# First pair's rows and units fetched under the last mixed head, and second buffers for the experts' down units, in a one-core mixer and mixture-of-experts kernel

**Profiler page.** How to read it: one execution, slowest core, us unless ns; L and a number is a source line. 1 busy time by engine, 2 the same in 40 slices (tenths; PEclk the granted TensorE clock), 3 DMA queues, 4 the chain that set the end, 5 groups by cost and what they waited for, 6 DMA issues and landing times.

```text
span 13067.2 us, 199937 instructions
## 1 busy us (share of the span) xinstructions
PE 12853.3 (98%) x58200; PEld 10686.0 (82%) x58201; DVE 6366.4 (49%) x7627; ACT 3504.4 (27%) x4781; POOL 7205.9 (55%) x7206
## 2 busy tenths in 40 slices
PE   9999998999999999999999999999999999999999
PEld 7888887888788888888888888888778788888888
DVE  6888887777533333343333433333443433333366
ACT  4444443333212212221212211222222211211132
POOL 6688875120256656665656655666656655655500
PEclk9999999999999999999999999999999999999999
DMA  4544444343445545565545654555665644544554
GB/s 150 157 124 120 117 127 106 83 118 84 104 97 116 116 97 116 116 142 106 133 97 116 138 114 97 133 128 140 147 147 116 167 97 97 110 97 97 105 161 156
DMA packets 1080150, 1564.13 MB, mean 120 GB/s; under 512 B 176581, under 2 KB 590017, under 8 KB 1079938
## 3 DMA queue, kind: packets, MB, share of 16 engines
q0 software_dynamic: 318112, 587.24, 25.7%
q1 hardware_dynamic: 370866, 689.25, 17.3%
q10 hardware_dynamic: 390960, 284.86, 8.1%
HBM read 995.67 MB, written 590.68 MB: 121 GB/s over the span
## 4 chain that ended last, share of the span: by engine, by line
PE 78%; issue 1%; DMA 1%; DVE 1%; ACT 1%; ACTq 0%; DVEq 0%; POOL 0%; POOLq 0%; SPq 0%
PE gps L1982 22%; PE ups L1982 22%; PE yps L1982 22%; PE xt L1946 6%; PE gps L1946 4%; PE hp L1946 4%; DMA hsd<-sig 1%; DVE wlo L1627 0%; DMA raw<-in_w_gu_dram 0%; DVEq L1137 0%; DMA xg<-xnd,xidx 0%; DMA hz<-hsd 0%; DVE xl L1627 0%; ACT whi L1492 0%; ACT whi L1497 0%
## 5 line engine op out<-in xcount | busy, mean ns | idle before, releaser
L1337 POOL DMA_INDIRECT x2d<-yrow,yidx x1086 | 1927.0, 1774 | 2554.6 <-DVE yrow L1836 2114.2
L1319 POOL DMA_INDIRECT xg<-xnd,xidx x2172 | 2186.6, 1007 | 989.4 <-issue 532.1
L1847 DVE TENSOR_TENSOR hp<-sig,ups 128x512 f32<-128x512 f32 x543 | 378.0, 696 | 3442.3 <-ACT sig L1543 2130.3
L1982 PE MATMUL gps<-whi,xh 128*128 128x512 f32 x4344 | 1692.7, 390 | 49.8 <-DVE xl L1627 43.1
L1982 PE MATMUL ups<-whi,xh 128*128 128x512 f32 x4344 | 1691.7, 389 | 0.0
L1982 PE MATMUL ups<-wlo,xh 128*128 128x512 f32 x4344 | 1691.5, 389 | 0.0
L1982 PE MATMUL gps<-wlo,xh 128*128 128x512 f32 x4344 | 1691.5, 389 | 0.0
L1982 PE MATMUL gps<-whi,xl 128*128 128x512 f32 x4344 | 1691.5, 389 | 0.0
L1982 PE MATMUL ups<-whi,xl 128*128 128x512 f32 x4344 | 1691.4, 389 | 0.0
L1982 PE MATMUL yps<-whi,xh 128*128 128x512 f32 x4344 | 1345.8, 391 | 46.3 <-DVE xl L1627 46.3
L1982 PE MATMUL yps<-wlo,xh 128*128 128x512 f32 x4344 | 1343.1, 390 | 0.0
(11 more groups left out here) (253 smaller groups left out, 24149.5 us busy)
## 6 DMA issues: line engine op xcount, KB each, us to landing
hsd<-sig ACTq DMA_DIRECT2D x2172, 64.0 KB
hz<-hsd ACTq DMA_DIRECT2D x543, 256.0 KB
raw<-in_w_gu_dram SPq DMA_DIRECT2D x128, 1024.0 KB
xg<-xnd SPq DMA_DIRECT2D x512, 128.0 KB
kT<-in_ctx_dram SPq DMA_DIRECT2D x64, 704.0 KB, 8.6
xg<-xnd,xidx POOLq DMA_INDIRECT x2172
xnd<-xn SPq DMA_DIRECT2D x65, 512.0 KB, 4.2
xin<-in_x_dram SPq DMA_DIRECT2D x64, 512.0 KB
```

Source lines behind the costliest of these rows:

```text
L1319: pool.indirect_dma_start(out=xg[:, i, q, :], out_offset=None, in_=quarter_rows, in_offset=bass.IndirectOffsetOnAxis(ap=xidx[i][:, q:q + 1 ...
L1337: pool.indirect_dma_start(out=half_rows, in_=yrow[:, i, a * 512:(a + 1) * 512], in_offset=None, out_offset=bass.IndirectOffsetOnAxis(ap=yi ...
L1847: dve.tensor_tensor(hp, hb, ups, ALU.mult).then_inc(h_done, 1)
L1982: ins = pe.matmul(ps, rows, w[:, i, :], start=first and n == 0, stop=last_one and n == 2)
```

**Old kernel.**

| what | value |
|---|---|
| time, median of 3 runs | 13044.12 us (13040.3 to 13050.17) |
| the profiled execution's own time | 13069.08 us |
| its span | 13067.2 us |
| TensorE busy (PE) | 12853.3 us, 98% |
| VectorE / ScalarE / GpSimd busy | 49% / 27% / 55% |
| mean granted TensorE clock | 0.993 of full speed |

**Computes.**

```python
# mixer: 64 heads of 8 channels
kv  = einsum('bhil,bhjl->bijhl', ctx, ctx)
out = causal_conv(kv, ssm_kernel) + kv * D
x   = x + einsum('bijhl,bhil->bjhl', out, layernorm(x))
# feed forward: H = 1024, E = 32 experts, I = 512, shared SI = 1024
h = layernorm(x).reshape(-1, 1024)                    # 8192 rows
scores = sigmoid(h @ router_w)
# 4 of 8 groups, then the best 8 experts of each row; weights scaled to sum 2.5
routed = sum over the 8 experts e of w_e * (silu(h @ w_gate[e]) * (h @ w_up[e])) @ w_down[e]
shared = (silu(h @ sw_gate) * (h @ sw_up)) @ sw_down
x = x + routed + shared
```

**Patch.** Four things are changed together.

- The buffers of the first gate pair (its two row tiles xg, units B21 and B11 in raw, and the split of B21) now lie in the memory of the even heads' buffers. Their loads start in step 66 of the mixer, when head 62 has been convolved, and B21 is split at the mixer's end.
- In the last block of the mixer the routing steps of an earlier group of rows move behind the sums of the last head on VectorE.
- The down units get four buffers of their own, two for each of two experts in turn. The down units of expert e now wait for the split of those of e-2, no longer e-1, and the buffer of a turn is read from a table by a register load.
- Around the first tile (and the last) the order on ScalarE and VectorE changes: splits of expert 0 and the first rows come earlier, and the product that frees a bank for the first tile comes ahead of a split.

```diff
+            def load_first_pair():                      # SyncE, in mix
+                sp.wait_ge(y_mm, GROUPS * (HEADS - 1))
+                sp.wait_ge(y4_mm, HEADS - 1)
+                sp.dma_start(early["raw"][0][:, :, :], shared_unit(0, U_21)).then_inc(early["u_ld"][0], 16)
+                for i in range(2):
+                    sp.wait_ge(xn_st[i], 16)
+                    load_tile(sp, xnd, early["xg"], i, i, early["s_ld"])
+                sp.dma_start(early["raw"][1][:, :, :], shared_unit(0, U_11)).then_inc(early["u_ld"][1], 16)
...
+                if isinstance(s.block, int) and 8 * s.block + s.u == HEADS + 2:
+                    load_first_pair()
...
+                if isinstance(s.block, int) and 8 * s.block + s.u == STEPS - 1:      # ScalarE, in mix
+                    act.wait_ge(early["u_ld"][0], 16)
...
+                    act.activation(early["whi"][:, :, :], early["raw"][0][:, :, :], ACT.Copy)\
+                        .then_inc(early["w_hi"], 1)
...
+                late = isinstance(s.block, int) and s.block == BLOCKS - 1 and s.u >= 2   # VectorE, in mix
                 for u in range(4):
-                    if routes(s, u, 2):
+                    if routes(s, u, 2) and not late:
                         route[u + 4](s.block - 2)
...
+                if late:
+                    route[s.u + 4](s.block - 2)
...
             walk(dve, step, seq)
+            dve.wait_ge(early["w_hi"], 1)
+            dve.tensor_tensor(early["wlo"][:, :, :], early["raw"][0][:, :, :], early["whi"][:, :, :].bitcast(F32),
+                              ALU.subtract).then_inc(early["w_lo"], 1)
...
+        down_raw = sb("down_raw", [P, 2 * DN, STRIPS, STRIP])       # feed_forward
...
+        def down_units(eng, e):
+            first = eng.value_load(con[0:1, bass.ds(C_TURN + e, 1)].bitcast(I32), min_val=0, max_val=DN)
+            return [down_raw[:, bass.ds(first + q, 1), :, :].rearrange("p o k x -> p (o k) x") for q in range(DN)]
...
-            load_rows(Pair(0), 0, 0)                                # SyncE, in feed_forward
-            load_unit(B21, 0)
-            load_rows(Pair(0), 0, 1)
-            for o in (B11, T1, T2, B22):
+            for o in (T1, T2, B22):
                 load_unit(o, 0)
             load_last_units(0)
...
-            with sp.Fori(1, E) as e:
-                for q in range(UNITS):
-                    if q < GU:
+            sp.wait_ge(done, done_at(T4, GATES))
+            for q in range(DN):
+                sp.wait_ge(w_ld[GU + q], 16)
+                load_down_unit(1, 1, q)
+            for q in range(GU):
+                sp.wait_ge(lo_gu, q + 1)
+                load_gate_unit(1, q)
+            with sp.Fori(0, (E - 2) // 2) as turn:
+                for slot in range(2):
+                    e = 2 * turn + 2 + slot
+                    for q in range(GU):
                         sp.wait_ge(lo_gu, GU * (e - 1) + q + 1)
-                    else:
-                        sp.wait_ge(lo_dn, DN * (e - 1) + q - GU + 1)
-                    load_expert_unit(e, q)
+                        load_gate_unit(e, q)
+                    for q in range(DN):
+                        sp.wait_ge(w_ld[GU + q], 16 * e)
+                    for q in range(DN):
+                        sp.wait_ge(lo_dn, DN * (e - 2) + q + 1)
+                        load_down_unit(e, slot, q)
...
             def split_dn(e):                                        # ScalarE; VectorE's likewise
+                down_unit = down_units(act, e)
                 for q in range(DN):
                     act.wait_ge(w_ld[GU + q], 16 * (e + 1))
-                    act.activation(whi[:, GU + q + 1, :, :], units[GU + q], ACT.Copy).then_inc(hi_dn, 1)
+                    act.activation(whi[GU + q][:, :, :], down_unit[q], ACT.Copy).then_inc(hi_dn, 1)
...
             walk_gates(dve, gate_step)                              # VectorE
-            x_turn(0, 0, 0)
-            xt_low(0)
-            split_gu(0, range(2, GU))
+            multiply_2(GATES - 1)
+            split_gu(0, range(3, GU))
             x_turn(1, 1, 0)
-            give_2(GATES - 1)
+            turn_2(GATES - 1)
             dve.wait_ge(tab_ld, 16)
             walk_tiles(dve, tile)
```

More of the change, by code:

```diff
@@ L72 @@
 C_QUAD = C_EPS + 1
-C_N = C_QUAD + 1
+C_TURN = C_QUAD + 1
+C_N = C_TURN + E
 F_EXPERT, F_FIRST, F_ROW = range(3)
@@ L94, in constants @@
     c[:, C_QUAD] = p // SQ
+    c.view(np.int32)[:, C_TURN:C_TURN + E] = DN * (np.arange(E) % 2)
     blank = np.zeros((1, P, 2), np.int32)
@@ L319, with load_tile, mix @@
 FIRST_COPIES, SECOND_COPIES, LAST_COPIES, LAST_SUMS = 10, 16, 22, 8 * LOOPED[1]
-def mix(nc, A, keep):
+def load_tile(sp, xnd, xg, tile, i, landed):
+    rows = xnd[bass.ds(tile * P, P), :].rearrange("(q s) (a l) -> a s q l", q=QUADS, a=QUADS)
+    for a in range(QUADS):
+        sp.dma_start(xg[a * SQ:(a + 1) * SQ, i, :, :], rows[a]).then_inc(landed[i], 16)
+def mix(nc, A, keep, early):
     x, ctx, kern, dvec, rw, bias = A["x"], A["ctx"], A["kern"], A["dvec"], A["rw"], A["bias"]
@@ L336, in mix @@
         kv = [sb(f"kv{i}", [P, 2, COLS]) for i in range(2)]
-        khi = [sb(f"khi{i}", [P, LB, COLS], F32R) for i in range(2)]
-        klo = [sb(f"klo{i}", [P, LB, COLS], F32R) for i in range(2)]
-        thi = [sb(f"thi{i}", [P, L], F32R) for i in range(2)]
+        khi = [early["khi0"], sb("khi1", [P, LB, COLS], F32R)]
+        klo = [early["klo0"], sb("klo1", [P, LB, COLS], F32R)]
+        thi = [early["thi0"], sb("thi1", [P, L], F32R)]
         tlo = [sb(f"tlo{i}", [P, L], F32R) for i in range(2)]
@@ L622, in step @@
                         .then_inc(x2T_copied, 1)
+                if isinstance(s.block, int) and 8 * s.block + s.u == STEPS - 1:
+                    act.wait_ge(early["u_ld"][0], 16)
+                    act.wait_ge(y_mm, GROUPS * (HEADS - 1))
+                    act.wait_ge(y4_mm, HEADS - 1)
+                    act.activation(early["whi"][:, :, :], early["raw"][0][:, :, :], ACT.Copy)\
+                        .then_inc(early["w_hi"], 1)
                 if s.on(NORM):
@@ L1023, with feed_forward @@
 LAST = EXPERT_TILES - 1
-def feed_forward(nc, A, keep):
+def feed_forward(nc, A, keep, early):
     xnd, acc, lists, out = A["xnd"], A["x2d"], A["lists"], A["out"]
@@ L1041, in feed_forward @@
         con, cnt, pair, place = (keep[k] for k in ("con", "cnt", "pair", "place"))
[L1042 to L1046, removed]
+        whi = [early["whi"]] + [sb(f"whi{q}", [P, STRIPS, STRIP], F32R) for q in range(1, UNITS)]
+        wlo = [early["wlo"]] + [sb(f"wlo{q}", [P, STRIPS, STRIP], F32R) for q in range(1, UNITS)]
+        raw_2 = sb("raw_2", [P, GU - 2, STRIPS, STRIP])
+        raw = early["raw"] + [raw_2[:, q, :, :] for q in range(GU - 2)]
+        with ExitStack() as pairs_only:
+            front = pairs_only.enter_context(nc.sbuf_tensor("front", [P, DN, STRIPS, STRIP], F32))
+            back = pairs_only.enter_context(nc.sbuf_tensor("back", [P, DN, STRIPS, STRIP], F32R))
+        down_raw = sb("down_raw", [P, 2 * DN, STRIPS, STRIP])
+        xg = early["xg"]
         xh, xl = sb("xh", [P, 4, KH, P], F32R), sb("xl", [P, 4, KH, P], F32R)
@@ L1077, in feed_forward @@
                    T4: lambda s: bank_a[s]}
+        op_hi = {o: whi[i][:, :, :] for i, o in enumerate((B21, B11, T1, T2, B22, T4))}
+        op_hi[T3] = back[:, 0, :, :]
+        op_lo = {o: wlo[o][:, :, :] for o in range(UNITS)}
+        op_lo[T4] = back[:, 1, :, :]
+        op_raw = [front[:, 0, :, :] if i == GU else raw[i][:, :, :] for i in RAW_OF]
+        xT_flat = front[:, 1, :, :].rearrange("p k x -> p (k x)")
+        xT = xT_flat.rearrange("p (i k t) -> p i k t", i=2, t=P)
         turned_h = (yrow[:, 0, I:2 * I], yrow[:, 1, 0:I])
         kept_1 = hz[:, :, :, :].rearrange("p q k s -> p (q k s)")
-        kept_2 = {False: yrow[:, 1, I:2 * I], True: raw[:, 4, 1, :]}
-        kept_5 = {False: yrow[:, 0, 0:I], True: raw[:, 4, 0, :]}
-        scratch = raw[:, 2:4, :, :].rearrange("p u k x -> p (u k x)")
+        kept_2 = {False: yrow[:, 1, I:2 * I], True: front[:, 0, 1, :]}
+        kept_5 = {False: yrow[:, 0, 0:I], True: front[:, 0, 0, :]}
+        scratch = raw_2[:, :, :, :].rearrange("p u k x -> p (u k x)")
         chosen = scratch[:, 0:RB * E].rearrange("p (t e) -> p t e", e=E)
@@ L1089, in feed_forward @@
                        .rearrange("p (c e) -> p c e", e=E - 1) for i in range(2))
-        xT_flat = xT[:, :, :, :].rearrange("p i k t -> p (i k t)")
         xg_flat = xg[:, :, :, :].rearrange("p i q l -> p (i q l)")
-        units = [raw[:, q, :, :] for q in range(UNITS - 1)] + [xT_flat.rearrange("p (k x) -> p k x", x=STRIP)]
         xhi, xlo = (t[:, 0:2, :, :].rearrange("p s k t -> p (s k) t") for t in (xh, xl))
@@ L1102, in feed_forward @@
                    for t in (yrow[:, :, :].rearrange("p i l -> p (i l)"),
[L1103 to L1107, removed]
+                             raw[2].rearrange("p k x -> p (k x)"))]
```

(125 more changed lines are left out.)

**Forecast.** TensorE, busy 98% of the span, was taken as the bound, so only its waits could shrink: 11 + 2.5 + 4 + 30 - 5, about 43 us less, gave 13001 us, range 12975 to 13035.

**After the run.** Run time went up by 0.58%.

The changed kernel takes 13120.86 us (median; 13119.56 to 13124.4), the kernel before 13046.07 us in the same comparison: a ratio of 1.0058, with a 95% interval of 1.0041 to 1.0076. It is 75 us slower.

What follows compares the result with a forecast made beforehand.

Steps and rivals of the forecast that it cites:

- The first pair's rows and units ready at the mixer's end, and the routing step behind the last sum: Mixer's end and start of gate pairs: 11 us less of TensorE's 16.4 us wait, last head's sum about 2.5 us sooner.
- The product that frees the first tile's bank, ahead of a split: First tile: TensorE's 6.8 us wait for a VectorE product shrinks by 4 us.
- The late gate products: Late, short experts: gate loads go out more than ten us earlier, taking 30 us off 43.1 us of waits.
- The cost of earlier down loads and of the register load: Down products in the expert tiles: 5 us added to 46.3 us of waits.
- the rival: Changes of experts: early down loads slow hidden rows, all 31 wait 4.3 us, 133 us, time near 13088 us; slower: chance 0.07.

**Why the prediction was wrong: three gains came, and the early down loads held up the hidden rows at nearly every change of experts.**

The forecast was 43 us less, and the kernel became 75 us slower. The main cause is that the second down buffers let 2 MB of down units leave right behind the gate units of the next expert, onto the transfer engines that the hidden rows of the present expert's first tile need at that moment. With the down loads alone put back behind the split of the expert before, and everything else of the change kept, the kernel took 13058.1 us, 62.8 us less than the changed one, and TensorE's waits for the hidden rows fell from 139.7 to 67.6 us, though 35.6 us of waits for late gate units came back.

- **The first pair's rows and units ready at the mixer's end, and the routing step behind the last sum: 13.5 us forecast, 13.0 us measured.** From the last head's third product to the first pair's product that waits for hz it was 60.93 us, and is 47.94 us. The mechanism was right; that the sum fits so well is partly luck. The wait for the first rows and units fell by 8.7 us (16.4 to 7.7), not 11, and the last head's sum comes 1.7 us sooner behind that third product (12.27 to 10.62), not 2.5. The other 2.6 us lie in other waits and in the matmuls of that stretch, which the forecast had not counted.
- **The product that frees the first tile's bank, ahead of a split: 4 us forecast, 5.2 us measured** in the wait (6.8 to 1.6 us), 3.9 us in the stage.
- **The late gate products, 30 us forecast: 39.7 us went.** With second down buffers the gate loads no longer queue behind the down units. All three late waits are gone; the 3.4 us left of 43.1 stand at the first tile. When the down loads were put back, the waits returned (39.0 us), which shows the mechanism.
- **The cost of earlier down loads and of the register load, 5 us forecast: this step failed.** The waits for the hidden rows went from 46.3 us in 20 cases to 139.7 us in 31. The forecast had the right object, "down units travel earlier, beside the hidden rows", and priced it as a trifle without looking how full the transfer engines are then. At one change of experts the rows' stores took 7.5 us from their last issue to the reload's, instead of 2.6 us, with the transfer engines at 342 GB/s instead of 204 GB/s. ScalarE splits the down units behind that reload, so the split came late as well. A quarter of the down bytes, sent at the same moment, left 84.2 us of waits; over the 67.6 us of late loads that is 33 us for each MB sent early at a change, and 36 us for each of the full 2 MB.
- **What the rival left out.** The forecast named the other side, all 31 changes waiting 4.3 us, 133 us and 13088 us in time. The waits came near that (139.7 us), but the time went 33 us higher, although the gate waits gave 10 us more than forecast. Behind a wait of 4.95 us pairs of matmuls took up to 1.05 us, at a granted clock of 0.50, and 4 us later 0.62 us again at a clock of 1.00. In the stage of the expert tiles TensorE stood 53.9 us longer, and its busy time grew by another 37.9 us (8891.2 to 8929.1 us). A wait of TensorE is dearer than its own length.
- **The register load.** Added alone to the kernel before, it cost 14.4 us (ratio 1.0011, interval 1.0001 to 1.0021), where 5 us stood for it and the early loads together; the interval is about 1 to 27 us, so its size is not well known. It stands between the hidden rows' reload and the split of the down units on ScalarE, 0.6 us long.

In the stage of the expert tiles the two traces give 93.3 us more of waits for the hidden rows, 39.7 us less of gate waits, and a stage longer by 91.8 us; the 38 us between are the slower matmuls. With the down loads put back, what is left of the change is 10.3 us slower than the kernel before (interval 0 to 25 us), and the stages make up about that: 13.0 and 3.9 us gained, 14.4 us lost to the register load, and 12.5 us more in the tiles. Of these 12.5 us, 4.3 us lie at the first tile, where the second expert's down units still left early, and the cause of the rest stays open; the stages come from single executions, which differ by several us.

ScalarE's stores and SyncE's loads are two streams here, and the stores took 7.5 instead of 2.6 us while the loads kept the transfer engines full (a share of 1.08). The Trainium skill, "DMA: Bandwidth & Descriptors", section "Issuing engines are not separate DMA queues", states that transfers started from different engines run on the same 16 transfer engines and interleave. The trace agrees with it.

Behind 4.95 us of standing the granted clock was 0.50 while the matmuls were slow, and 1.00 once they were at their full rate. The Trainium skill, "TensorE: Matmul & The Clock Gate", part 1, section "What's actually happening", names two rates, 1.2 and 2.4 GHz, and the lower one behind idleness. The trace agrees: 0.50 and 1.00 of full speed are these two.

**What to carry to other kernels.**

A second buffer does not only lift a wait, it also moves a transfer; before it is built, look which small, latency-bound transfer the bulk load will now meet, and how full the transfer engines are in that stretch. If the round trip of a tile through memory is on the path of the busiest engine, keep large loads out of it: let the bulk load start on an event behind the trip. With the down loads put back behind the split of the expert before this gave 62.8 us, but the gate loads queued behind them again; a start behind the trip that leaves the gate loads free was not tried. Price a recurring wait of TensorE with the slower matmuls behind it.

**What the runs showed of the hardware that was not expected.**

The stores that suffered are small (four of 64 KB for a tile) and went out on another engine's queue than the loads, and still took 7.5 instead of 2.6 us behind 2 MB; with 0.5 MB in the same place it was 3.8 us (4398.49 to 4402.33). The mixer's body took 2157.56 us in one profiled execution and 2131.08 us in another of the same code, a difference as large as several of the effects studied here, so stages were compared from stage points of their own and not by the span.
